# Graph transformer with gathered edges: groups of four slots, value rows added by TensorE alone, x and h kept by place

## The edit

- Edge groups are four slots wide instead of two (`WIDE = 4`); the own row's slot is the first of group 0. Groups per layer go from 147 to 75. DVE does one multiplication, one sum and one weighing per group; the addition of two value rows on DVE is gone, and PE adds every slot's value row by its own identity matmul.
- The ring has 44 cells of one slot each, a group takes contiguous cells, gathers are issued up to 3 groups ahead. Ring, transposed adjacency and scratch of the first stage share one buffer `big`.
- x stays in SBUF by place from layer 0 on, h is kept in SBUF by place; the scatter and the reload of both are gone. So after layer 0 the own rows (q, k, v) are stored and loaded by place with plain DMAs, and only k and v are scattered, 26 indirect DMAs per writing stage.
- GAT stage: the transposed adjacency is gathered whole (26 indirect DMAs at the end of layer 0), all 26 tiles are aggregated first, the sums go to DRAM and are gathered by place, and then comes the pipeline of projection, norm and q, k, v. Gain and offset of its norm move from POOL to DVE.
- The first stage writes the transposed adjacency four tiles at a time, in runs of 512 bytes (before: rows of 3328 bytes per tile).

```diff
-RING = 22
-AHEAD = 5
+CELLS = 44
+WIDE = 4
+LANDINGS = 22
+AHEAD = 3
...
-    duos = [1 + -(-c // 2) for c in slots]
+    groups = [-(-(c + 1) // WIDE) for c in slots]
+    def width(t, j):
+        return min(WIDE, slots[t] + 1 - WIDE * j)
...
# first stage, SP: the transposed adjacency
-                    if t < T:
+                    if t < T and (t % 4 == 3 or t == T - 1):
                         sync.wait_ge(S["edges_f8"], t + 1)
-                        sync.dma_start(adjT_d[t], at_st[:, t % 3, :]).then_inc(S[f"adjT_moved_{t % 3}"], 16)
+                        c, n = t // 4 * P, (t % 4 + 1) * P // 4
+                        sync.dma_start(adjT_d[:, c:c + n].rearrange("(m p) n -> p m n", p=P),
+                                       at_f[:, t // 4 % 2, :, 0:n]).then_inc(S[f"adjT_moved_{t // 4 % 2}"], 16)
...
# attention layer, PE
-                        pe.matmul(ps_a[:, 0:D], identf[:], ring[:, k % RING, 0, D:2 * D], start=(j == 0),
-                                  stop=(j == duos[t] - 1)).then_inc(S["spread"], 1)
+                        n = width(t, j)
+                        for i in range(n):
+                            m = pe.matmul(ps_a[:, 0:D], identf[:], cells(t, j)[:, i, D:2 * D], start=(j == 0 and i == 0),
+                                          stop=(j == groups[t] - 1 and i == n - 1))
+                        m.then_inc(S["spread"], 1)
...
# attention layer, DVE
-                        dve.tensor_tensor(prod[:, k % 2, 0:n, :], ring[:, k % RING, 0:n, 0:D], q, ALU.mult).then_inc(S["product"], 1)
-                        bg.advance()
+                        dve.tensor_tensor(prod[:, k % 2, 0:n, :], cells(t, j)[:, :, 0:D], q, ALU.mult).then_inc(S["product"], 1)
+                        bg.advance(2)
...
-                        last = dve.tensor_tensor(v, v, w.unsqueeze(3).to_broadcast([P, n, HEADS, HD]), ALU.mult)
+                        dve.tensor_tensor(v, v, w.unsqueeze(3).to_broadcast([P, n, HEADS, HD]), ALU.mult).then_inc(S["spreadable"], 1)
...
-                        if n == 2:
-                            last.then_inc(vec.sem, vec.one())
-                            m = vec.n
-                            bg.advance()
-                            dve.wait_ge(vec.sem, m)
-                            of = ring[:, k % RING, :, D:2 * D]
-                            last = dve.tensor_tensor(of[:, 0, :], of[:, 0, :], of[:, 1, :], ALU.add)
-                        last.then_inc(S["spreadable"], 1)
-                        bg.advance()
+                        bg.advance(2)
...
# attention layer, POOL
-                            for i in range(2):
-                                t = 2 * g + i
-                                if L == 0:
-                                    at = bass.IndirectOffsetOnAxis(ap=ids[:, t:t + 1], axis=0)
-                                    pool.wait_ge(S["o0_free"], uses.no("o0", phase, f"gat_tile{i}", g))
-                                    pool.indirect_dma_start(xh_d, at, xh_st[:, b, i, :], None).then_inc(S[f"xh_stored_{b}"], 16)
...
+                            scatter_kv(pool, phase, g, next_table)
...
+                    adjacency = list(range(T)) if L == 0 else []
+                    def fetch_adjacency(m):
+                        if m == 0:
+                            pool.wait_ge(S["spread"], U0 + N_GROUPS)
+                        pool.indirect_dma_start(big[:, m * NP // 4:(m + 1) * NP // 4], None, adjT_d,
+                                                bass.IndirectOffsetOnAxis(ap=ids[:, m:m + 1], axis=0)).then_inc(S["adjT_in"], 16)
...
# GAT stage, SP and PE
-                        sync.dma_start(h_in[:, a:b, :], both[:, :, D:]).then_inc(S["xh_landed"], 16)
-                        sync.dma_start(x[:, a:b, :], both[:, :, 0:D]).then_inc(S["xh_landed"], 16)
...
+                    for t in range(T):
+                        sync.wait_ge(S["sums_added"], 2 * t + 2)
+                        sync.dma_start(sums_d[t * P:(t + 1) * P, :], sum_st[:, t % 2, :]).then_inc(S[f"sums_stored_{t % 2}"], 16)
...
+                    pe.wait_ge(S["adjT_in"], 16 * T)
+                    for t in range(T):
+                        if t >= 2:
+                            pe.wait_ge(S["sums_kept"], t - 1)
+                        for m0 in range(T):
+                            m = pe.matmul(ps_q[:, t % 2, 0:GW], atb[:, m0, t * P:(t + 1) * P], gh[:, m0, :],
+                                          start=(m0 == 0), stop=(m0 == T - 1))
+                        m.then_inc(S["aggregated"], 1)
...
# GAT stage, POOL
+                    for b in range(2):
+                        pool.wait_ge(S[f"sums_stored_{b}"], 16 * PAIRS)
+                    def sums_of(g):
+                        for t in (2 * g, 2 * g + 1):
+                            pool.indirect_dma_start(sums[:, t, :], None, sums_d, bass.IndirectOffsetOnAxis(
+                                ap=ids[:, t:t + 1], axis=0)).then_inc(S[f"sums_in_{t % 4}"], 16)
```

More of the change, by code:

```diff
@@ L118, in graph_layers @@
     slots = [SLOTS[b] for b in block_at]
-    duos = [1 + -(-c // 2) for c in slots]
-    first_duo = [sum(duos[:t]) for t in range(T)]
-    N_DUOS = sum(duos)
+    groups = [-(-(c + 1) // WIDE) for c in slots]
+    first_group = [sum(groups[:t]) for t in range(T)]
+    N_GROUPS = sum(groups)
+    def width(t, j):
+        return min(WIDE, slots[t] + 1 - WIDE * j)
+    cell_of, freed_by, owner, cell = {}, {}, {}, 0
+    for t in range(T):
+        for j in range(groups[t]):
+            size = width(t, j) + (j == 0)
+            cell = 0 if cell + size > CELLS else cell
+            cell_of[t, j] = cell
+            freed_by[t, j] = max([owner.get(c, -1) for c in range(cell, cell + size)])
+            for c in range(cell, cell + size):
+                owner[c] = first_group[t] + j
+            cell += size
     with ExitStack() as top:
@@ L320, in qkv_act, with qkv_sync @@
                 act.wait_ge(S["o0_full"], k_out)
[L321 to L327, removed]
+                if n == 0 and g > 0:
+                    act.wait_ge(S[f"kv_stored_{i}"], 16 * g)
+                elif n > 0 and (n - 1) * PAIRS + g > 0:
+                    act.wait_ge(S[f"kv_scattered_{i}"], 16 * ((n - 1) * PAIRS + g))
+                    act.wait_ge(S[f"own_stored_{i}"], 16 * ((n - 1) * PAIRS + g))
+                act.activation(kv_st[:, i, 0:2 * D], ps_o[:, 0, 0:2 * D], ACT.Copy).then_inc(S["o0_free"], 1)
             else:
                 act.wait_ge(S["v_full"], n * T + t + 1)
-                act.activation(kv_st[:, i, D:2 * D], ps_o[:, 1, 0:D], ACT.Copy).then_inc(S["o1_free"], 1)
-        def qkv_sync(sync, phase, n, stage, g, table):
+                act.activation(kv_st[:, i, 2 * D:3 * D], ps_o[:, 1, 0:D], ACT.Copy).then_inc(S["o1_free"], 1)
+        def qkv_sync(sync, phase, stage, g):
             if stage[0] != "v":
@@ L482, in edges @@
                     act.wait_ge(S[f"adj_landed_{t % 3}"], 16 * (t // 3 + 1))
[L483 to L486, removed]
+                    if t >= 8 and t % 4 == 0:
+                        act.wait_ge(S["numbered"], NF * (t - 4))
+                        act.wait_ge(S[f"adjT_moved_{t // 4 % 2}"], 16 * (t // 8))
+                    act.activation(of_tile(t), adj_i[:, t % 3, :].rearrange("p (m n) -> p m n", m=T), ACT.Sign,
+                                   saturate=False).then_inc(S["edges_f8"], 1)
                 load_nodes(range(2), S["x_landed_0"])
@@ L858, in edge_steps @@
                 if t >= 2:
-                    mixed.insert(2, ("end", t - 2, 0))
+                    mixed.insert(len(head), ("end", t - 2, 0))
                 steps += mixed
@@ L987, in layer_sync @@
                         for t, j in gather_at.get(u, []):
-                            if L == 2 and j == 0:
+                            if L > 0 and j == 0:
                                 load_own(t)
@@ L1084, in feed_forward @@
                             x2_ready(pe, g)
-                            turn_pair(pe, xh_st[:, g % 2, :, 0:D], uses.no("t", phase, stage, g))
+                            turn_pair(pe, x[:, 2 * g:2 * g + 2, :], uses.no("t", phase, stage, g))
                         elif stage[:8] == "gat_tile":
@@ L1236, in normal_out @@
                         bg.complete(chain_of["sum", t])
-                        dve.wait_ge(S["spread"], U0 + first_duo[t] + duos[t])
+                        dve.wait_ge(S["spread"], U0 + first_group[t] + groups[t])
                         dve.wait_ge(vec.sem, inverse_at[t])
@@ L1350, in layer_pool @@
                             gather(t, j)
+                        if u >= len(steps):
+                            for m in adjacency[:2]:
+                                fetch_adjacency(adjacency.pop(0))
                         for stage, g in plan.get(u, []):
                             feed_forward(stage, g)
+                    for m in adjacency:
+                        fetch_adjacency(m)
                 with nc.Block() as block:
```

(79 more changed lines are left out.)

498 lines of the change are left out of this document (241 added, 257 removed).

## The program it belongs to

```python
def attention_layer(x, adj, ...):            # L0, L2, L3
    q, k, v = split(layer_norm(x, g1, be1) @ w_qkv)          # 8 heads of 32
    scores = where(adj != 0, q @ k.T * SCALE, -inf)          # per head
    x = x + (softmax(scores) @ v) @ w_proj + b_proj
    return x + gelu(layer_norm(x, g2, be2) @ w1 + b1) @ w2 + b2   # 256 -> 1024 -> 256

def gat_layer(x, adj, ...):                  # L1
    h = x @ Wt.T + bt                                        # 64 features
    s = leaky_relu(h @ Wa.T + ba, 0.2)
    w = softmax(where(adj > 0, s, -9e15), axis=1)            # s is one score per row
    y = x + (w @ h) @ Wp.T + bp
    return gamma * normalised(y) + beta
```

## Baseline

| | us | share of the span |
|---|---|---|
| profiled execution's own time | 1976.18 | |
| span | 1974.4 | |
| PE (TensorE) busy | 1430.8 | 72% |
| DVE (VectorE) busy | 1376.9 | 70% |
| POOL (GpSimd) busy | 1003.6 | 51% |
| ACT (ScalarE) busy | 601.9 | 30% |
| mean granted TensorE clock | 0.861 of full | |

### One profiled run, no edit

How to read it: one execution, slowest core, us unless ns; L and a number is a source line. 1 busy time by engine, 2 the same in 40 slices (tenths; PEclk the granted TensorE clock), 3 DMA queues, 4 the chain that set the end, 5 groups by cost and what they waited for, 6 DMA issues and landing times. The chain is left out here.

```text
span 1974.4 us, 21690 instructions
## 1 busy us (share of the span) xinstructions
PE 1430.8 (72%) x6500; PEld 1061.6 (54%) x6500; DVE 1376.9 (70%) x3617; ACT 601.9 (30%) x1081; POOL 1003.6 (51%) x1167
## 2 busy tenths in 40 slices
PE   3877305987788873799458887889871689798866
PEld 2544102766576652677226665666650367576655
DVE  5988438887978740666398878877612988889860
ACT  3665100432242311233204333343320124143321
POOL 1000356777676601244476767676215555756661
PEclk9998755999898986899759998999995699898988
DMA  9998346666665504443576667666216555765530
GB/s 359 370 379 326 112 123 185 201 194 176 196 189 169 166 7 152 132 166 138 186 213 197 199 186 221 191 202 202 83 53 225 186 168 169 202 188 169 154 120 11
DMA packets 126559, 358.47 MB, mean 182 GB/s; under 512 B 29076, under 2 KB 46744, under 8 KB 123096
## 3 DMA queue, kind: packets, MB, share of 16 engines
q0 software_dynamic: 68336, 223.81, 37.9%
q1 hardware_dynamic: 52872, 129.48, 18.2%
q10 hardware_dynamic: 5216, 3.58, 0.6%
HBM read 293.40 MB, written 63.39 MB: 181 GB/s over the span
## 5 line engine op out<-in xcount | busy, mean ns | idle before, releaser
L1318 POOL DMA_INDIRECT gathered_edges<-node_rows,neighbour_rows x693 | 702.5, 1014 | 214.4 <-issue 197.6
L1034 PE MATMUL ps_a<-gathered_edges,identity_f 128*128 128x256 f32 x882 | 322.7, 481 | 342.2 <-DVE gathered_edges L1210 236.5
L1034 PEld LDWEIGHTS ps_a<-gathered_edges,identity_f 128*128 128x128 f32 x882 | 178.4, 228 | 439.5 <-DVE gathered_edges L1210 253.6
L1172 DVE TENSOR_TENSOR query_times_key<-gathered_edges 128x512 f32<-128x512 f32 (+1 forms) x441 | 270.3, 616 | 85.5 <-DMA gathered_edges<-node_rows,node_of_place 30.8
L1068 PE MATMUL ps_w<-ff_input_transposed,w_and_w 128*128 128x256 f32 x1248 | 308.2, 404 | 8.1 <-ACT ff_input_transposed L287 8.1
L1080 PE MATMUL ps_o<-w_and_w,ff_hidden 128*128 128x256 f32 x1248 | 291.6, 385 | 0.0
L1068 PEld LDWEIGHTS ps_w<-ff_input_transposed,w_and_w 128*128 128x128 f32 x1248 | 255.3, 207 | 50.9 <-ACT ff_input_transposed L287 11.7
L1178 DVE TENSOR_REDUCE edge_scores<-query_times_key 128x16 f32<-128x512 f32 (+1 forms) x441 | 268.3, 610 | 2.5
L1210 DVE TENSOR_TENSOR gathered_edges<-gathered_edges,ps_q 128x512 f32<-128x512 f32 (+1 forms) x441 | 267.3, 606 | 3.8 <-ACT ps_q L1110 2.9
L1080 PEld LDWEIGHTS ps_o<-w_and_w,ff_hidden 128*128 128x128 f32 x1248 | 236.3, 192 | 40.2 <-issue 9.0
L305 PE MATMUL ps_o<-w_qkv,qkv_input_transposed 128*128 128x512 f32 (+1 forms) x624 | 238.6, 516 | 22.5 <-issue 21.5
(11 more groups left out here) (169 smaller groups left out, 1767.6 us busy)
## 6 DMA issues: line engine op xcount, KB each, us to landing
adj_by_target<-adj_by_target_tile SPq DMA_DIRECT2D x26, 1664.0 KB, 13.4
node_rows<-kvq_to_store SPq DMA_DIRECT2D x52, 384.0 KB, 2.5
gathered_edges<-node_rows,neighbour_rows POOLq DMA_INDIRECT x693, 3.8
adj_transposed<-adj_transposed_tile SPq DMA_DIRECT2D x26, 416.0 KB, 12.9
adj_transposed_in<-adj_transposed SPq DMA_DIRECT2D x26, 416.0 KB, 3.2
own_rows_by_place<-kvq_to_store SPq DMA_DIRECT2D x26, 384.0 KB, 2.7
gathered_edges<-own_rows_by_place SPq DMA_DIRECT2D x26, 384.0 KB, 4.5
node_rows<-x_nodes SPq DMA_DIRECT2D x52, 128.0 KB, 2.7
```

What stands on the lines that cost most here:

```text
L1034: pe.matmul(ps_a[:, 0:D], identf[:], ring[:, k % RING, 0, D:2 * D], start=(j == 0), stop=(j == duos[t] - 1)).then_inc(S["spread"], 1)
L1172: dve.tensor_tensor(prod[:, k % 2, 0:n, :], ring[:, k % RING, 0:n, 0:D], q, ALU.mult).then_inc(S["product"], 1)
L1318: pool.indirect_dma_start(ring[:, k % RING, i, :], None, halves_d[table], bass.IndirectOffsetOnAxis(ap=nbr_row[:, t, c:c + 1], axis=0)).th ...
```

## Timing with the edit

Run time went up by 4.1%.

The changed kernel took 2054.0 us (median of 4 runs, 2047.72 to 2058.44) against 1974.1 us before: ratio 1.0407, 95% interval 1.0384 to 1.043. It is 80 us slower, where 1905 us was forecast.

A forecast was written before the change was run, and what follows sets the result against it. No engine alone was taken as the limit, with PE then taking the lead from DVE. About 25 us saved in each attention layer, -5 middle stage and +10 first stage sum to -70 us: 1905 us, range 1845 to 1965.

The forecast's parts named there:

- DVE loses about 235 us, 78 a layer: Attention layers, DVE: 330 additions removed, 140 us, plus 97 us of fixed cost saved by wider groups; about 235 us in all.
- PE gains 142 us, partly hidden: Attention layers, PE: 771 additions instead of 441 add 142 us, 47 a layer, partly hidden.
- About 25 us of DVE's saving arrive in each attention layer: Attention layers: PE takes the lead from DVE, so only about 25 of 78 us arrive in each of layers 0, 1, 2.
- a window where PE was busy 88% and DVE 82%: Attention layers, 1250 to 1350 us: PE busy 88 us of 100, DVE 82, so no engine alone is the limit.
- Wider groups only save fixed cost: DVE: 441 groups become 225, three kinds of operation each, about 150 ns an instruction, saving 97 us.
- 26 fewer indirect DMAs on POOL, about 33 us each in layers 0 and 1: POOL: no scatter of x and h in layer 0, own rows by plain load in layer 1; about 33 us each.
- The middle stage is near even: Middle (GAT) stage: aggregation begins about 40 us earlier, but its 65 us stand alone; taken as -5 us.
- The first stage pays 10 us for small pieces: First stage: the transposed adjacency leaves in 512-byte pieces while DMA is full, +10 us.
- The strongest way to a slower end, PE and the serial middle stage swallow the gain, and the small pieces cost 40 us: 1995 us: Rival: PE and middle stage swallow the gain, first-stage pieces cost 40 us, about 1995 us; slower was given 0.13.

## Review

### Why the prediction was wrong

The forecast was 1905 us, and the kernel took 2054.0 us against 1974.1 before (ratio 1.0407, 1.0384 to 1.043).

**The main cause.** PE executes a fixed order, and in every pair of tiles one stretch of it, from the turn (transposition) of the normalised rows through the up-projection to the next pair's projection, decides when DVE may go on. The change put the value additions there in blocks of up to four additions, in a stretch where `down0`, the first quarter of the down-projection (2.24 us), also stood in the first and last attention layers. These took 21 and 28 us more (440.7 and 426.4 us). The middle one, where `down0` already stood later, lost nothing (436.8 against 437.4 us). Counted in the kernels' order, 13.6 additions a pair stand on that stretch after the change and 6.5 before. In the traces the stretch took on average 18.7 us instead of 17.7 in the first attention layer and 17.2 instead of 15.6 in the last; in the middle one 19.7 and 19.9. The changed kernel with `down0` three ticks of the order later (a pair of tiles has ten) and what follows it one tick later, so that `down0` runs while DVE is busy, took 1969.3 us (ratio 0.999), 85 us less. The stretch then took 17.0 and 15.1 us. The same move in the kernel before gave only 16 us (1957.3 us). So about 69 us arise where the change meets this order, and not from the order by itself. The mean granted clock of TensorE rose with the later `down0` too, from 0.89 to 0.95 and from 0.88 to 0.93 in the two layers, and PE was then busy 36 us less there with the same instructions; how much of the time is the clock's doing, no run separates.

**What the order does not explain.** That the time came back to that of before is a sum of two things. The profiled runs show 48 us of the loss in the three attention layers and 31 us outside them (6 in the first stage, 16 in the GAT stage, 8 ahead of the last attention layer, 2 at the end; rounded). The later `down0` took 74 us off the layers, more than they had lost, and 17 us off the rest. With it in both kernels, the change still costs 28 us outside the layers, gains 26 us in layer 0 and nothing in the other two (3 and 1 us longer). Most of these 28 us stay unexplained. And 1969.3 us is still 64 us above the forecast.

**Point by point.**

- *DVE loses about 235 us, 78 a layer.* Right for the operations named: the 140 us of additions went, and the three kinds of group operation fell from 807 to 708 us, 99 us against 97 forecast. DVE's busy time fell by less, 63, 58 and 62 us in the three attention layers and 170 us in all, with 10 us more in the GAT stage. The records of DVE instructions overlap, and busy time counts an overlap once: added up one by one, they came to 1609 us before and 1389 after, 219 us less.
- *PE gains 142 us, partly hidden.* About right as a size: the additions rose by 118 us busy. Where in PE's order they would stand, the forecast did not ask.
- *About 25 us of DVE's saving arrive in each attention layer.* This is the step that failed. The layers took 21 us more, 1 us less and 28 us more. The forecast looked at a window where PE was busy 88% and DVE 82% and took both as near a limit; but PE and DVE wait for each other in a loop: work taken off DVE mostly becomes waiting for PE (in the middle layer 58 us of DVE's busy time went and its wait for the projection grew by 41 us), and work queued on PE ahead of the projection can lengthen the loop. With the additions on PE alone, in the old groups of two, the kernel took 1984.4 us: 140 us of DVE work removed, 10 us lost. With half of the additions back on DVE in the changed kernel, 2014.7 us, the layers took 1261.4 us together, 42 us less than with the change. Only in layer 0, and only with the later `down0` in both kernels, did the forecast 25 us appear (26), and no run shows what made that layer differ.
- *Wider groups only save fixed cost.* Missed. The changed kernel with groups of two, all additions on PE, took 1990.2 us: the groups of four cost 64 us, although they save DVE 36 us busy over the whole kernel. There are 15.5 steps a pair instead of 26.6, so work is placed in larger blocks; groups of two have 11.7 additions on the deciding stretch, groups of four 13.6. Weighing the value rows of a group in two halves gave back 18 us, halves as steps of their own 34 us; what the rest of the 64 consists of stays open. The 64 and the 85 us of the later `down0` are not to be added up; no run has both edits. Gathers issued earlier gave nothing (2051.9 us).
- *26 fewer indirect DMAs on POOL, about 33 us each in layers 0 and 1.* POOL was hardly what these layers waited for: from 330 to 700 us of the changed kernel DVE waited 15 us for gathered rows and 115 for the projection and the sums on PE, from 1060 to 1430 us 16 and 82.
- *The middle stage is near even.* 16 us slower, from the last addition of layer 0 to the first of the next attention layer (276.6 to 292.5). The aggregation was to begin about 40 us earlier and began at 806.3 instead of 801.2 us, 65 us after the last addition instead of 87: 22 us gained. It ran alone for 62 us, and projection and norms followed it. No run took this stage by itself apart, so its share rests on the traces.
- *The first stage pays 10 us for small pieces.* 6 us, of which 3 stay with groups of two.
- *The strongest way to a slower end, PE and the serial middle stage swallow the gain, and the small pieces cost 40 us: 1995 us.* The right engine and the right direction, 59 us short. The first stage as a whole lost 6 us, not 40; for PE it stopped at no gain and did not ask what the additions delay.

**Fixed cost on DVE.** 1024 elements took 1215 ns, 512 took 683 and 256 took 417: 1.04 ns an element and about 150 ns an instruction. The Trainium skill, "VectorE: DVE Perf Modes", section "The TRN2 errata — SBUF-src ops pay a fixed extra latency per instruction", gives a measured fixed term of about 150 cycles and a clock of 0.96 GHz, an estimate of 156 ns by that page; the trace agrees, with about 150 ns.

### What to carry to other kernels

Before moving work from one engine to another, find the loop that both take part in and ask on which leg of it the work will stand: PE work queued ahead of the result that DVE waits for can lengthen the loop, the same work queued behind it can fall into time in which PE is idle anyway. A growing wait alone proves no loss: it grows as well where the waiting engine has less to do. After a change of grain, retune the places of the interleaved stages. Here `down0` three ticks later, with what follows it one tick later, was worth 85 us in the changed kernel and 16 us in the old one, and even then the change cost 12 us. And cut the time into stages before explaining it: 31 of the 80 us lay outside the three layers from which the forecast took its gain.

### What the runs showed of the hardware

- Four additions in a row on PE ran at 0.216 us a pass (1.73 us for 8, in the changed kernel), while one addition at a time took 366 ns a pass on average before (322.7 us for 882): 771 additions cost only 1.36 times as much busy time as 441.
- Leaving 546 of the additions out, 181 us of PE's busy time, shortened the kernel by 89 us (one run), and moving 58 us of `down0` (2.24 us x 26), with what follows it one tick later, by 85 us. The second is more than its own duration. The mean granted clock of the profiled runs was 0.902 against 0.878, and PE's busy time fell by 40 us with the same 7160 matmuls (1489.1 against 1529.3). How much of the 85 us is the clock no run separates.
